# Source weights in four parts, a reordered span chain on VectorE, and a residual written into PSUM by ScalarE

**Profiler page.** How to read it: one execution, slowest core, us unless ns; L and a number is a source line. 1 busy time by engine, 2 the same in 40 slices (tenths; PEclk the granted TensorE clock), 3 DMA queues, 4 the chain that set the end, 5 groups by cost and what they waited for, 6 DMA issues and landing times.

```text
span 482.5 us, 6857 instructions
## 1 busy us (share of the span) xinstructions
PE 463.4 (96%) x2309; PEld 314.9 (65%) x2310; DVE 294.7 (61%) x576; ACT 204.8 (42%) x368; POOL 107.0 (22%) x116
## 2 busy tenths in 40 slices
PE   7989889999999999999999999999999999999995
PEld 2434346666666666966776685677666768788884
DVE  5887799899889898485012679777114121741323
ACT  1788785455446454373044123675222112432000
POOL 0000077778777630000000330000000006000000
PEclk9999999999999999999999999999999999999999
DMA  8969677988898854999798799669695906200011
GB/s 249 424 253 416 236 218 224 305 291 263 277 293 296 297 178 175 402 338 388 311 373 338 275 320 359 253 283 361 247 390 245 362 31 176 88 1 0 24 44 43
DMA packets 29640, 121.21 MB, mean 251 GB/s; under 512 B 4331, under 2 KB 7355, under 8 KB 25247
## 3 DMA queue, kind: packets, MB, share of 16 engines
q1 hardware_dynamic: 17950, 92.33, 50.3%
q0 software_dynamic: 7856, 24.91, 16.3%
q10 hardware_dynamic: 3792, 3.43, 2.3%
HBM read 113.85 MB, written 6.82 MB: 250 GB/s over the span
## 4 chain that ended last, share of the span: by engine, by line
PE 78%; DMA 9%; DVE 6%; issue 3%; DVEq 1%; ACT 1%; POOL 0%; SPq 0%; POOLq 0%
PE ps L1507 14%; PE ps L1450 14%; PE ps L1326 10%; PE ps L1290 10%; PE ps L1545 9%; PE ps L1374 4%; PE ps L1378 4%; DMA basis<-in_basis 4%; PE ps L1375 3%; DMA W2T<-in_root 3%; PE ps L1490 3%; PE ps L1268 2%; PE ps L1256 2%; DMA u_rows<-X 1%; PE ps L1315 1%
## 5 line engine op out<-in xcount | busy, mean ns | idle before, releaser
L620 POOL DMA_DIRECT2D X<-w_layer x32 | 16.8, 659 | 216.4 <-DMA w_layer<-ev 216.4
L1326 PE MATMUL ps<-xT_lo,xT_hi 128*128 128x512 f32 x237 | 60.8, 402 | 1.3 <-DVE x L1002 1.2
L611 POOL DMA_INDIRECT X<-u_rows,esrc x40 | 45.4, 1136 | 71.2 <-DMA u_rows<-X 57.2
L1290 PE MATMUL ps<-basis,sel 128*32 128x512 f32 x496 | 57.2, 596 | 2.4 <-DMA basis<-in_basis 2.4
L1326 PEld LDWEIGHTS ps<-xT_lo,xT_hi 128*128 128x128 f32 x237 | 42.7, 188 | 17.0 <-issue 6.5
L1545 PE MATMUL ps<-Xr,CT_r 128*128 128x512 f32 x200 | 47.0, 389 | 0.0
L611 POOL DMA_INDIRECT x_sb<-u_rows,esrc x39 | 43.6, 1118 | 12.6 <-issue 10.4
L1545 PEld LDWEIGHTS ps<-Xr,CT_r 128*128 128x128 f32 x200 | 37.5, 188 | 7.8
L699 ACT ACTIVATE rhi<-x 128x512 fp32r<-128x512 f32 x60 | 35.1, 630 | 13.6 <-DVE x L1002 13.4
L1009 DVE SCALAR_TENSOR_TENSOR rlo<-x,rhi 128x512 fp32r<-128x512 f32 x60 | 39.4, 684 | 0.0
L1290 PEld LDWEIGHTS ps<-basis,sel 128*32 128x32 f32 x496 | 14.7, 109 | 33.0 <-issue 28.0
(11 more groups left out here) (232 smaller groups left out, 806.8 us busy)
## 6 DMA issues: line engine op xcount, KB each, us to landing
basis<-in_basis SPq DMA_DIRECT2D x29, 2048.0 KB, 10.5
X<-in_eaT SPq DMA_DIRECT2D x20, 256.0 KB, 4.5
basis<-in_basis SPq DMA_DIRECT2D x8, 512.0 KB, 7.4
X<-w_layer POOLq DMA_DIRECT2D x32, 128.0 KB, 3.0
w_layer<-ev SPq DMA_DIRECT2D x13, 256.0 KB, 10.7
X<-in_WhhT SPq DMA_DIRECT2D x3, 1024.0 KB, 15.1
basis_apart<-in_basis SPq DMA_DIRECT2D x1, 2048.0 KB, 19.1
X<-in_WihT SPq DMA_DIRECT2D x2, 1024.0 KB, 10.8
```

The lines of the kernel that those rows point to most:

```text
L611: nc.gpsimd.indirect_dma_start(gat[e % GATHERS], None, t["u"][:, :], bass.IndirectOffsetOnAxis(ap=esrc[:, e:e + 1], axis=0)).then_inc(gat_ ...
L1290: mm = pe.matmul(bank[32 * g:32 * g + 32], sel[:, layer, s], held[:, g, s2], start=(s == 0), stop=(s == 3), tile_position=(0, 32 * g))
L1326: mm = pe.matmul(ps[:, EA_BANKS[s]], part[:, u % 2, s * P:(s + 1) * P], w, start=(i == 0), stop=(i == 2))
```

**Old kernel.**

- time, median of 3 runs: 484.5 us (483.43 to 484.99)
- the profiled execution's own time: 484.26 us
- its span, first to last instruction: 482.5 us
- TensorE products busy: 463.4 us, 96%
- VectorE busy: 294.7 us, 61%
- ScalarE busy: 204.8 us, 42%
- chain that ended last: PE 78%, DMA 9%, DVE 6%
- granted TensorE clock: 0.999

**Reference program.**

```python
m = relu(concat([h[src], edge_attr], 1) @ W1.T + b1) @ W2.T + b2      # first layer
...
x = layernorm(x + first_layer)
# second part, twice:  out = segment_sum(gate_r * x[col] @ w_r) + x @ root + bias
out = rgcn(relu(rgcn(x)))
return layernorm(x + out)
```

**Modification.** Start: `W1aT` comes in four transfers on SyncE's queue, each with a semaphore of its own, and not as one on ScalarE's; SyncE no longer waits for it before it issues the bias and the basis blocks. ScalarE issues the first node tile, then waits for the third part of the weights before it issues the other four. TensorE makes no dummy products ahead of the first source tile and waits for each part of the weights apart. VectorE packs the first spans one operation sooner and reads the span of window 0 right after; the five operations on a window's further tiles are moved into window 0, one ahead of each `hot_keys`.

End: for each output tile of layer 1, ScalarE copies the residual `x1` into the PSUM bank six jobs ahead, TensorE adds onto it, and VectorE's sum is left out: the layer norm reads the bank.

```diff
@@ -338,7 +338,7 @@
         span_in = sem("span_in")
         const_in = sem("const_in")
         att_in = sem("att_in")
-        w1a_in = sem("w1a_in")
+        w1a_in = [sem(f"w1a_in{k}") for k in range(KT)]
         xt_in = [sem(f"xt_in{n}") for n in range(NT)]
         x_in = sem("x_in")
         w1b_in = sem("w1b_in")
@@ -429,6 +429,7 @@
         flag_ready = sem("flag_ready")
         ct_rounded = sem("ct_rounded")
         out_ready = sem("out_ready")
+        residual_in_bank = sem("residual_in_bank")
 
         def filled(u):
 
@@ -490,7 +491,8 @@
             ranks = t["tab"][:, 1, 0, 0:WINS].rearrange("o t -> t o")
             for a, b in ((drow[:], t["dstrow"]), (ident[:], t["ident"]), (win, ranks)):
                 sp.dma_start(a, b).then_inc(span_in, 16)
-            sp.wait_ge(w1a_in, 16)
+            for k in range(KT):
+                sp.dma_start(W1aT[:, k], t["W1aT"][:, k]).then_inc(w1a_in[k], 16)
             for a, b in ((halves[:], t["halves"]), (bias_raw, t["bias"]), (picks_raw, t["picks"])):
                 sp.dma_start(a, b).then_inc(bias_in, 16)
             for group in range(2):
@@ -635,8 +637,9 @@
             for a, b in ((iota[:, 0:NP], t["iota"][:, 0:NP]), (esrc[:], t["src"]), (edst[:], t["dst"]),
                          (etyp[:], t["typ"])):
                 act.dma_start(a, b).then_inc(idx_in, 16)
-            act.dma_start(W1aT, t["W1aT"]).then_inc(w1a_in, 16)
             for n in range(NT):
+                if n == 1:
+                    act.wait_ge(w1a_in[KT - 2], 16)
                 act.dma_start(xT[:, :, n * P:(n + 1) * P], t["xT"][:, :, n * P:(n + 1) * P]
                               ).then_inc(xt_in[n], 16)
 
@@ -748,8 +751,13 @@
                 act.wait_ge(w_in[r], 16 * 2 * KT * (layer + 1))
                 nc.scalar.copy(w_hi[:, r], w_raw[:, r]).then_inc(w_hi_ready, 1)
 
+            def residual_into_bank(name):
+
+                drained_by(act, jobs.list[jobs.at[name] - 8][0])
+                nc.scalar.copy(ps[:, jobs.bank(name)], x1[:, name[2]]).then_inc(residual_in_bank, 1)
+
             nw = EARLY
-            for name, e in jobs.list:
+            for turn, (name, e) in enumerate(jobs.list):
                 kind = name[0]
                 bank = ps[:, jobs.bank(name)]
                 if e == "A":
@@ -798,6 +806,8 @@
                         ins = nc.scalar.activation(Mhi[m][:, r], bank, ACT.Copy,
                                                    scale=gate[:, layer, 2 * m + r:2 * m + r + 1])
                     ins.then_inc(upper_ready, 1)
+                if turn + 6 < len(jobs.list) and jobs.list[turn + 6][0][:2] == ("out", 1):
+                    residual_into_bank(jobs.list[turn + 6][0])
                 if name == jobs.list[0][0]:
                     drain_sums()
                 if name == ("agg", 0, 1):
@@ -902,22 +912,32 @@
             step(dve.tensor_scalar(gspf[:, 0], ps[0:1, 3, 0:WINS], float(REACH), -1.0, ALU.max, ALU.mult))
             dve.tensor_tensor(codef, codef, keyf[:], ALU.add)
             step(dve.tensor_scalar(gspf[:, 0], gspf[:, 0], float(ET), None, ALU.add))
+            nc.vector.scalar_tensor_tensor(out=gspan[:, 0], in0=ps[0:1, 3, WINS:2 * WINS], scalar=float(GPACK),
+                                           in1=gspf[:, 0], op0=ALU.mult, op1=ALU.add).then_inc(spans_in_sbuf, 1)
             nc.vector.scalar_tensor_tensor(out=keyf[:], in0=keyf[:], scalar=-float(SPAN) / NP, in1=srcf[:],
                                            op0=ALU.mult, op1=ALU.add)
-            nc.vector.scalar_tensor_tensor(out=gspan[:, 0], in0=ps[0:1, 3, WINS:2 * WINS], scalar=float(GPACK),
-                                           in1=gspf[:, 0], op0=ALU.mult, op1=ALU.add).then_inc(spans_in_sbuf, 1)
-            step(nc.vector.scalar_tensor_tensor(out=gspf[:, 1], in0=gspf[:, 0], scalar=float(REACH),
-                                                in1=ps[0:1, 3, WINS:2 * WINS], op0=ALU.add, op1=ALU.subtract))
             dve.tensor_tensor(codef, codef, dstf[:], ALU.add)
-            step(dve.tensor_scalar(gspf[:, 1], gspf[:, 1], -1.0, 0.0, ALU.mult, ALU.max))
-            step(dve.tensor_tensor_scan(gspf[:, 2], gspf[:, 1], gspf[:, 1], 0.0, ALU.add, ALU.bypass))
             for q in range(FOLD):
-                dve.tensor_scalar(pattern[:, WIN * q:WIN * (q + 1)], iota[:, 0:WIN], float(q * NP), None, ALU.add)
-            step(dve.tensor_tensor(gspf[:, 3], gspf[:, 2], gspf[:, 1], ALU.subtract))
-            nc.vector.scalar_tensor_tensor(out=gspan[:, 1], in0=gspf[:, 3], scalar=float(GPACK - REACH),
-                                           in1=gspf[:, 0], op0=ALU.add, op1=ALU.subtract).then_inc(extra_spans, 1)
-            dve.wait_ge(extra_spans, 1)
+                last = dve.tensor_scalar(pattern[:, WIN * q:WIN * (q + 1)], iota[:, 0:WIN], float(q * NP), None, ALU.add)
+            last.then_inc(dve_step, 1)
+            steps[0] += 1
+            dve.wait_ge(spans_in_sbuf, 1)
             ahead = window_span(dve, 0)
+            dve.wait_ge(dve_step, steps[0])
+
+            def further_tiles(stage):
+
+                if stage == 0:
+                    return nc.vector.scalar_tensor_tensor(out=gspf[:, 1], in0=gspf[:, 0], scalar=float(REACH),
+                                                          in1=ps[0:1, 3, WINS:2 * WINS], op0=ALU.add, op1=ALU.subtract)
+                if stage == 1:
+                    return dve.tensor_scalar(gspf[:, 1], gspf[:, 1], -1.0, 0.0, ALU.mult, ALU.max)
+                if stage == 2:
+                    return dve.tensor_tensor_scan(gspf[:, 2], gspf[:, 1], gspf[:, 1], 0.0, ALU.add, ALU.bypass)
+                if stage == 3:
+                    return dve.tensor_tensor(gspf[:, 3], gspf[:, 2], gspf[:, 1], ALU.subtract)
+                return nc.vector.scalar_tensor_tensor(out=gspan[:, 1], in0=gspf[:, 3], scalar=float(GPACK - REACH),
+                                                      in1=gspf[:, 0], op0=ALU.add, op1=ALU.subtract)
 
             def lower_attributes(u):
 
@@ -944,7 +964,13 @@
                     dve.wait_ge(hot_free, (w - 1) * REACH)
                 hot_codes(w * REACH % RING, w, first, REACH)
                 for i in range(REACH):
+                    if w == 0:
+                        if i >= 1:
+                            dve.wait_ge(extra_spans, i)
+                        further_tiles(i).then_inc(extra_spans, 1)
                     hot_keys((w * REACH + i) % RING, first + i).then_inc(hot_ready, 1)
+                if w == 0:
+                    dve.wait_ge(extra_spans, REACH)
                 with dve.If(end > first + REACH):
                     earlier = extras(dve, w)
                     with dve.Fori(first + REACH, end) as tile:
@@ -1166,9 +1192,8 @@
                         dve.wait_ge(upper_ready, jobs.upper[name])
                         ins = dve.tensor_tensor(xT_lo[:, :, cols], bank.rearrange("p (k n) -> p k n", k=KT),
                                                 xT_hi[:, :, cols].bitcast(F32), ALU.subtract)
-                    elif kind == "out":
-                        ins = dve.tensor_tensor(h1[:, name[2]], bank, x1[:, name[2]], ALU.add)
-                    ins.then_inc(drained["V"], 1)
+                    if kind != "out":
+                        ins.then_inc(drained["V"], 1)
                 if name == jobs.list[0][0]:
                     dve.wait_ge(sums_done, UNITS + 2)
                     for n in R_BY_DVE:
@@ -1221,8 +1246,7 @@
                     dve.tensor_tensor(bn[:, 1], bn_rows[:, 1], bn[:, 1], ALU.subtract).then_inc(bn_ready, 1)
                     dve.wait_ge(bn_ready, 1)
                 if kind == "out" and name[1] == 1:
-                    drained_by(dve, name)
-                    layer_norm(h1[:, name[2]], h1[:, name[2]], NT + name[2], out_ready)
+                    layer_norm(bank, h1[:, name[2]], NT + name[2], out_ready)
 
         @block.tensor
         def _(pe):
@@ -1251,26 +1275,27 @@
                                start=True, stop=True)
             mm.then_inc(ends_row, 1)
 
-            def add_bias(bank, which, pick, start=True):
+            def add_bias(bank, which, pick, start=True, stop=False, seeded=False):
 
                 return pe.matmul(bank, picks[:, pick:pick + 1].broadcast_to([P, P]), bias[:, which], start=start,
-                                 stop=not start)
+                                 stop=stop, skip_group_check=seeded)
 
             def source_rows(n, half):
 
                 bank = ps[:, 6 + n % 2]
                 if half == 0:
-                    pe.wait_ge(w1a_in, 16)
                     pe.wait_ge(xt_in[n], 16)
                     if n >= 2:
                         pe.wait_ge(u_drained, n - 1)
                 for k in (2 * half, 2 * half + 1):
+                    if n == 0:
+                        pe.wait_ge(w1a_in[k], 16)
                     pe.matmul(bank, xT[:, k, n * P:(n + 1) * P], W1aT[:, k], start=(k == 0), stop=False)
 
             def source_bias(n):
 
```

(17 more changed lines are left out.)

**Forecast.** VectorE's one-hots and register loads were taken to bound the kernel up to about 31 us, then TensorE nearly to the end; 0.5 us at the start plus 0.57 at the end, about 1.1, gave 483.4 us, range 482.3 to 484.7.

**Outcome.** Slower: a run takes 2.2% more time than it did.

The changed kernel took 494.90 us (median of 10 runs, 492.84 to 499.51) and the kernel before 484.24 us (10 runs, 483.42 to 487.17): 10.7 us slower, a ratio of 1.0221 with a 95% interval of 1.0189 to 1.0252. It is slower beyond doubt; whether by more than 2%, the interval leaves open. The profiled execution took 499.19 us, with a span of 497.3 us and a mean granted clock of 0.978.

What follows compares the result with a forecast made beforehand.

Steps and rivals of the forecast that it cites:

- the strongest to the other side: Windows 1 and 3: late-issued node tiles run against basis blocks, TensorE stalls 2.5 us beyond slack, 486 us; slower 0.09.
- The first source tile: TensorE at the start: without dummy products and with weights in parts, starts near 8 us, done by 12, off the path.
- The span chain: VectorE at the start: first one-hot 1.2 us sooner, about 0.7 us given back in window 0, 0.5 us left.
- The end: After the last product: residual sum leaves the chain, scaling from PSUM may take 0.70 us for 0.55, net gain 0.57 us.
- The copies by ScalarE and the products onto a written bank: Layer 1 residual in PSUM: ScalarE has room for five copies; biases and products onto a written bank cost TensorE nothing new.

**Why the prediction was wrong.**

The forecast was 483.4 us, 0.23% faster, with a range from 482.3 to 484.7; measured were 494.9 us against 484.2, 2.2% slower.

**The main cause.** Four of the five node tiles were held on ScalarE's queue until the third part of the source weights had landed, at about 8 us. By then SyncE, which no longer waited for anything, had issued 6.3 MB of basis blocks and small weights. The two queues then moved packets in equal numbers, 507 and 495 from 12 to 26 us, but with 5.56 MB for the basis blocks and 0.25 MB for the tiles. So the first held tile, 256 KB, landed only when the basis blocks were through, and the five tiles took 20.5 us from issue to landing in the median, in place of 6.6. TensorE waited 10.7 us for the second node tile. Behind the start TensorE bounds the kernel nearly to the end, so the delay stayed. Two runs show it from both sides: with the hold taken out and all else as changed the kernel took 484.88 us (ratio to the kernel before 1.0005), and with the hold kept but the basis blocks issued only after the last tile had landed it took 484.71 us (1.0004), the tiles landing in 4.3 us. With the dummy products put back ahead of the first source tile the time stayed at 494.85 us, so they were not it.

**The step that failed.** The prediction named this very way as the strongest to the other side: tiles issued after the third part, running against basis blocks that start sooner. The sum of the forecast had nothing for it. As a rival it was priced at 2.5 us of stalls beyond TensorE's slack, 486 us, and slower got a chance of 0.09. Both were too small: one stall alone was 10.7 us. The price did not say how long such a tile takes to land, and the trace of the kernel before had rows for that. Its issues of transfers near 35 us:

```profile
33.33 0.81 SPq L467 DMA_DIRECT2D basis<-in_basis  x2
...
36.17 0.35 ACTq L686 DMA_DIRECT2D w_layer<-ev  x1
```

From issue to landing, for transfers issued between 0 and 45 us:

```profile
X<-in_W1bT SPq DMA_DIRECT2D x1, 256.0 KB, 13.8
...
w_layer<-ev ACTq DMA_DIRECT2D x1, 256.0 KB, 11.7
```

The stretch from 12 to 31 us, with the GB/s last:

```profile
12.00:31.00 19.00, 16.47 (x76) 6.85 (x74) 15.44 (x56) 15.23 (x46) 0.00 (x0) 1.00 0.97 398
```

On ScalarE's queue a transfer of 256 KB, issued at 36.17 us behind two basis blocks of 2 MB that SyncE had issued from 33.33 us on, took 11.7 us to land. On SyncE's own queue one of 256 KB right behind two basis blocks took 13.8 us. The engines moved 398 GB/s between 12 and 31 us. An estimate from these rows: 6.3 MB are 16 us, so a tile issued after 8 us that lands behind them lands near 25 us; TensorE wants it at 17, and the stall is about 8 us. That could be read before the run.

The Trainium skill ("DMA: Bandwidth & Descriptors", section on queues, rings and completion order) states that each DMA engine goes round the queues packet by packet. The trace agrees, with 507 and 495 packets in the same 14 us. An equal share of packets is not an equal share of bytes: an estimate from these counts has the 512 packets of 0.5 KB of one tile take 14.5 us, as long as the other queue has work.

The order of issue alone did not decide. With the hold taken out, the last tile was issued 3.5 us ahead of the first basis block and still took 25.5 us; it landed at 31 us, with the last block. The other four landed sooner, in 9.2 us in the median of all five, and TensorE wanted the last one only at 34.7 us, so the time did not suffer.

**What the stall did to the clock.** In the changed kernel the granted clock was 1.00 while TensorE worked from 2 to 13 us, 0.50 in the idle stretch from 18 to 28 us, and stayed at 0.50, which is 1.2 GHz, until about 34.5 us, when TensorE had been at work again for about 6 us; the four records of the second tile took 3.78 us in place of 1.96. It fell the same way, to 0.52, with the dummy products ahead. The Trainium skill ("TensorE: Matmul & The Clock Gate", Part 1) says that the throttled state is the default and activity releases it; the trace agrees, with 0.50 up to 34.5 us and 0.84 in the half microsecond after.

**The first source tile.** The prediction had it start near 8 us, without the dummy products, and be done by 12. It ran from 8.96 to 13.54 us in the changed kernel, and took 4.58 us where it took 4.01 before and 4.07 with the dummy products put back. With the hold taken out it took 5.57 us. The tile was late, but VectorE's one-hots kept their spacing to 0.01 us, so it was off the path, as the prediction had said.

**The span chain.** The prediction had 0.5 us for it: 1.2 us won ahead of the first one-hot, 0.7 given back in window 0. Alone it made the kernel 0.98 us faster (483.56 us, ratio 0.9967, 0.9946 to 0.9988), while its trace shows 0.38 us at window 1 (1.62 won, of which 0.11 by an earlier start that the change does not touch, and 1.24 given back) and 0.47 us at the last source tile. The step was right in kind; its parts were each too small, and that the net in the trace is near the forecast is in part luck, as the two errors offset each other. Why the medians show twice what the trace does stays open.

**A cost that was not in the sum.** The prediction let VectorE's chain start as before. In the changed kernel it started at 5.10 us, not 3.88, when the last of three small transfers had landed; the profile names a table of 20 numbers. What differs there is that the weights follow the table on its own queue in four transfers from 2.12 us on, in place of one transfer on the other queue from 2.65 us. With all loads of the start as before, and the rest of the change kept, it started at 3.89 us; that it is the four transfers which delay it was not tried alone. With the hold taken out it was 4.75 us, 0.98 later than with the span chain alone, and the one-hots of windows 0 and 1 were 0.98 us later too. That is more than the 0.38 us that the span chain had won there: window 1 came 0.60 us later than in the kernel before. By the traces the 0.50 us gained at the end bring that back to 0.1 us slower, and the measured ratio is 1.0005 (0.9985 to 1.0024). So two gains and this cost leave a kernel without the hold that is no faster.

**The end.** The prediction had 0.57 us: 0.72 for the sum less 0.15 for a scaling that reads PSUM. The trace has 0.50: the sum is gone, and the scaling took 0.81 us in place of 0.55. The copies by ScalarE and the products onto a written bank cost nothing that the traces show: from the first copy of the edge sums to the last product it took 287.4 us with and without them. That both gains add up was not shown: with the loads and the dummy products as before, the kernel took 484.02 us, ratio 0.9990 (0.9971 to 1.0009). The 0.47 and 0.50 us of the traces lie inside that interval, and so does no gain at all.

**What to carry to other kernels.**

Before holding a transfer back, add up the bytes that the other queues will be moving meanwhile, and divide by the rate that the trace shows: a transfer in small packets beside one in large packets may land after all of it, however small it is, and even when it was issued first. A wait that looks useless at the start of a queue may be what keeps large prefetches behind the small tiles that are needed first. And where small constants start the longest chain, look at what is issued right behind them: here VectorE's chain started 1 us later with loads there, though that was not tried alone.

**What the runs showed of the hardware.**

- A 256 KB transfer on one queue landed 20.5 us after its issue when 6.3 MB had been issued on another queue just ahead, and 4.3 us after it when they had not (medians).
- While both queues had work, from 12 to 26 us, they moved 507 and 495 packets; one had 5.56 MB in them and the other 0.25 MB.
- A transfer of 256 KB issued 3.5 us ahead of the first of three blocks of 2 MB on another queue took 25.5 us and landed with the last of them.
- A table of 20 numbers, issued at 1.67 us, and two small transfers ahead of it let VectorE start at 3.77 to 3.89 us with a single large transfer of weights following from 2.65 us on another queue, and at 4.75 to 5.13 us with four following from 2.12 us on its own.
- VectorE's statistics of 128x512 took 0.70 us from SBUF and 0.71 from PSUM, the scaling 0.55 and 0.81 us: only the second has a price for PSUM.
